# A graph layer on one core: feed-forward steps of the last two tiles get new places, the last tile's own product moves ahead, the last store is split

## The edit

Five edits, all at the end of the program. (1) The FFN steps of the last pair of tiles get slots of their own, given as slots of the pair (0 to 69) and not as slots of a third of it; tile T-1's blocks are slots 35 to 65. The FFN of tile T-3 moves forward by one to six slots, that of T-2 by five to seven on TensorE. (2) The FFN of tile T-2 adds u from `u_g`, where VectorE made it; its store to memory and its load are gone. (3) `own_part`, the bias and the self weight's products of `relations`, runs for the last tile after its block 28, three blocks from its end. (4) The last store, of 106 rows, becomes two, of 96 and 10 rows. (5) The order of the loads and stores at the end follows.

```diff
+def in_pair(at):
+    return tuple(tuple(k * PSLOT + a for a in steps) for k, steps in enumerate(at))
+PE_AT, ACT_AT, DVE_AT, PE_AT_0, ACT_AT_0, DVE_AT_0 = (
+    in_pair(at) for at in (PE_AT, ACT_AT, DVE_AT, PE_AT_0, ACT_AT_0, DVE_AT_0))
+PE_AT_END = (PE_AT[0], (22, 29, 30, 35, 36, 38), (41, 48, 49, 55, 57, 60))
+ACT_AT_END = (ACT_AT[0], (23, 29, 31, 32, 33, 34, 37), (43, 48, 50, 51, 52, 53, 58))
+DVE_AT_END = (DVE_AT[0], (23, 25, 30, 31, 33, 35, 37, 39), (42, 45, 49, 50, 53, 55, 59, 61))
+OWN_AT = TAIL_TB - 3
...
-                if isinstance(p, int) and p == T - 1:
+                if isinstance(p, int) and p >= T - 2:
                     return
                 sp.wait_ge(s["u_out"], stored * 16)
                 sp.dma_start(u_p, u_d[bass.ds(p, 1), :, :].rearrange("o p d -> (o p) d"))\
...
-                    sp.dma_start(out[(T - 1) * P:N, :], o_p[0:TAIL, :]).then_inc(s["out_done"], 16)
+                    for p0, p1 in ((0, TAIL // 16 * 16), (TAIL // 16 * 16, TAIL)):
+                        sp.dma_start(out[(T - 1) * P + p0:(T - 1) * P + p1, :], o_p[p0:p1, :])\
+                          .then_inc(s["out_done"], 16)
...
-            sp_g_and_p(J2 - 1)
+            g_load(T - 2, T)
+            p_load(T - 3, T - 2)
+            p_store(T - 4)
+            p_load(T - 2, T - 2)
+            g_load(T - 1, T)
+            p_store(T - 3)
+            p_load(T - 1, T - 2)
+            p_store(T - 2)
             p_store(T - 1)
...
             def u_part(t):
                 dve.wait_ge(s["w_done"], t + 1)
-                if not isinstance(t, int) or t:
+                if isinstance(t, int) and t == T - 1:
+                    dve.wait_ge(s["p_x1"], T - 1)
+                elif not isinstance(t, int) or t:
                     dve.wait_ge(s["u_out"], t * 16)
...
-                    if isinstance(p, int) and p == T - 1:
-                        dve.wait_ge(s["u_ready"], T)
+                    if isinstance(p, int) and p >= T - 2:
+                        dve.wait_ge(s["u_ready"], p + 1)
                         dve.tensor_tensor(x1, B5[:, 0:D], u_g[:, :], ALU.add).then_inc(s["p_x1"], 1)
...
+            def relations(t):
+
+                if not isinstance(t, int) or t < T - 1:
+                    own_part(t)
                 for h in range(H):
                     pe.wait_ge(s["hi_done"], (QUARTERS * t + 3) * H + h + 1)
...
                     if before and b == 0:
                         relations(t - 1)
+                    if isinstance(t, int) and t == T - 1 and b == OWN_AT:
+                        own_part(t)
```

More of the change, by code:

```diff
@@ L470, in sp_g_and_p @@
                 p_store(p + 2)
-                if not isinstance(j, int) or j < J2 - 1:
-                    g_store(t + 1)
+                g_store(t + 1)
             p_load(0, L1)
@@ L477, in _ @@
                 sp_g_and_p(j)
-            sp_g_and_p(J2 - 1)
+            g_load(T - 2, T)
[6 more added lines that the diff above has]
+            p_store(T - 2)
             p_store(T - 1)
-            sp.wait_ge(s["out_done"], T * 16)
+            sp.wait_ge(s["out_done"], (T + 1) * 16)
             for buf in range(TBUFS):
@@ L814, in g_and_p @@
                     slot = half * TB + b
-                    for k, a in enumerate(at[slot // PSLOT] if slot < PS * PSLOT else ()):
-                        if slot % PSLOT == a:
-                            p_act(p0 + slot // PSLOT, STEPS[k])
+                    for q, steps in enumerate(at):
+                        for k, a in enumerate(steps):
+                            if slot == a:
+                                p_act(p0 + q, STEPS[k])
                     if b in LAST:
@@ L825, in _ @@
                 g_and_p(2 * j + (L1 + 1), 1, PS * j)
-            g_and_p(T - 2, 0, PS * (J2 - 1))
-            g_and_p(T - 1, 1, PS * (J2 - 1))
+            g_and_p(T - 2, 0, PS * (J2 - 1), ACT_AT_END)
+            g_and_p(T - 1, 1, PS * (J2 - 1), ACT_AT_END)
             for k in STEPS:
@@ L1345, in g_and_p @@
                         u_part(t - 1)
-                    for k, a in enumerate(at[slot // PSLOT] if slot < PS * PSLOT else ()):
-                        if slot % PSLOT == a:
-                            p_dve(p0 + slot // PSLOT, STEPS[k])
+                    for q, steps in enumerate(at):
+                        for k, a in enumerate(steps):
+                            if slot == a:
+                                p_dve(p0 + q, STEPS[k])
                     if b - 1 in LAST:
@@ L1357, in _ @@
                 g_and_p(2 * j + (L1 + 1), 1, PS * j)
-            g_and_p(T - 2, 0, PS * (J2 - 1))
-            g_and_p(T - 1, 1, PS * (J2 - 1))
+            g_and_p(T - 2, 0, PS * (J2 - 1), DVE_AT_END)
+            g_and_p(T - 1, 1, PS * (J2 - 1), DVE_AT_END)
             u_part(T - 1)
@@ L1459, in agg, with own_part @@
                 last.then_inc(s["blocks_used"], 1)
-            def relations(t):
+            def own_part(t):
                 pe.wait_ge(s["xg_in"], (t + 1) * 32)
@@ L1563, in p_pe @@
                 if step == "mix":
-                    if isinstance(p, int) and p == T - 1:
-                        pe.wait_ge(s["p_in"], p * 32 + 16)
+                    if isinstance(p, int) and p >= T - 2:
+                        pe.wait_ge(s["p_in"], (T - 2) * 32 + (p - (T - 3)) * 16)
                     else:
@@ L1627, in g_and_p @@
                     agg(t, b, four, place)
-                    for k, a in enumerate(at[slot // PSLOT] if slot < PS * PSLOT else ()):
-                        if slot % PSLOT == a:
-                            p_pe(p0 + slot // PSLOT, STEPS[k])
+                    for q, steps in enumerate(at):
+                        for k, a in enumerate(steps):
+                            if slot == a:
+                                p_pe(p0 + q, STEPS[k])
                     if before and b == 0:
                         relations(t - 1)
+                    if isinstance(t, int) and t == T - 1 and b == OWN_AT:
+                        own_part(t)
             g_and_p(L1, 0, 0, L1 // 4, 0, PE_AT_0, before=False)
@@ L1641, in _ @@
             for place in range(4):
-                g_and_p(T - 4 + place, place % 2, PS * (J2 - 2 + place // 2), T // 4 - 1, place)
+                g_and_p(T - 4 + place, place % 2, PS * (J2 - 2 + place // 2), T // 4 - 1, place,
+                        PE_AT if place < 2 else PE_AT_END)
             p_pe(T - 1, STEPS[0])
```

## The program it belongs to

```python
xn = _layernorm(x)                                    # x: 6250 nodes x 256
x = x + gnn(xn, edges, types) + mix(xn)               # 206250 edges, 16 relations; linear attention
x = x + ffn(_layernorm(x))                            # shared MLP + best 2 of 4 experts

def gnn(x, (src, dst), edge_type, W_rel, W_self, bias):
    xw = jnp.einsum('nd,rdh->nrh', x, W_rel)
    messages = xw[src, edge_type]
    agg = jax.ops.segment_sum(messages, dst, num_segments=6250)
    return relu(agg + x @ W_self + bias)
```

## The kernel as it stood

| what | value |
|---|---|
| time, median of 3 runs | 2268.11 us (2265.7 to 2269.8) |
| profiled execution: span; its own time is not recorded beside it | 2262.1 us |
| TensorE busy | 1968.5 us (87%) |
| GpSimd busy | 1663.8 us (74%) |
| VectorE busy | 1250.0 us (55%) |
| ScalarE busy | 721.2 us (32%) |
| mean granted TensorE clock | 0.960 of full speed |

### Its profile

The page is one execution under the profiler, slowest core; times in us unless marked ns, Lnnn a source line. Parts: engine busy times, 40 slices in busy tenths (PEclk is TensorE's granted clock), DMA queues, the critical chain, the costliest instruction groups (busy, mean ns, idle before and its releaser), DMA issues.

```text
span 2262.1 us, 52981 instructions
## 1 busy us (share of the span) xinstructions
PE 1968.5 (87%) x18196; PEld 1624.3 (72%) x18196; DVE 1250.0 (55%) x4419; ACT 721.2 (32%) x1811; POOL 1663.8 (74%) x1750
## 2 busy tenths in 40 slices
PE   0369888888888889999989999998998999999997
PEld 0247666676666668878878787787887787787786
DVE  6666556546645655555554555564555455455543
ACT  4533223323322322332332333333333233233332
POOL 4677777777777777777777777777777777777771
PEclk9979999999989999999999999999999999999998
DMA  7655445444544444444444444444444444444441
GB/s 244 214 147 154 134 138 146 140 131 145 147 132 142 148 131 127 136 127 119 140 127 120 136 127 123 136 126 122 129 134 123 125 138 122 125 136 124 126 130 29
DMA packets 156393, 305.40 MB, mean 135 GB/s; under 512 B 37042, under 2 KB 99995, under 8 KB 155854
## 3 DMA queue, kind: packets, MB, share of 16 engines
q0 software_dynamic: 80912, 223.59, 34.8%
q1 hardware_dynamic: 73603, 78.44, 10.7%
q10 hardware_dynamic: 1630, 0.04, 0.0%
HBM read 270.00 MB, written 31.96 MB: 133 GB/s over the span
## 4 chain that ended last, share of the span: by engine, by line
PE 49%; POOL 23%; issue 10%; DVE 7%; DMA 7%; ACT 2%; POOLq 0%; DVEq 0%; ACTq 0%; SPq 0%
POOL ring L553 23%; PE bank L1455 13%; PE bank L1474 12%; PE bank L1477 6%; DMA ring<-table,idx_now 5%; PE bank L1469 3%; PE bank L1594 2%; PE bank L1573 2%; PE bank L1497 1%; PE bank L1589 1%; DVE hot L1085 1%; PE bank L1619 1%; PE bank L1608 1%; PE bank L1603 1%; PE bank L1616 1%
## 5 line engine op out<-in xcount | busy, mean ns | idle before, releaser
L553 POOL DMA_INDIRECT ring<-table,idx_now x1675 | 1614.4, 964 | 504.0 <-issue 459.5
L1455 PE MATMUL bank<-hot,ring 128*128 128x256 f16 (+10 forms) x9392 | 780.4, 236 | 135.7 <-DMA ring<-table,idx_now 100.3
L1455 PEld LDWEIGHTS bank<-hot,ring 128*128 128x128 f16 x9392 | 673.3, 99 | 210.7 <-DVE hot L1085 61.6
L1085 DVE TENSOR_SCALAR hot<-iota,key_now,hot_v 128x272 f16<-128x272 f16 (+8 forms) x1711 | 507.9, 350 | 18.8 <-PE bank L1455 3.0
L1474 PE MATMUL bank<-wr,s_hi 128*128 128x256 f16 x3136 | 369.0, 277 | 0.0
L1474 PEld LDWEIGHTS bank<-wr,s_hi 128*128 128x128 f16 x3136 | 313.4, 100 | 56.1 <-issue 9.0
L718 ACT ACTIVATE s_hi<-bank 128x512 f16<-128x512 f32 x392 | 212.1, 593 | 281.9 <-PE bank L1455 278.3
L1106 DVE SCALAR_TENSOR_TENSOR s_lo<-s_hi,bank 128x512 f16<-128x512 f16 x392 | 250.5, 679 | 37.8 <-ACT s_hi L718 37.7
L1477 PE MATMUL bank<-wr,s_lo 128*128 128x256 f16 x1568 | 187.2, 273 | 0.0
L1115 DVE SCALAR_TENSOR_TENSOR u_g<-bank,x_g 128x256 f32<-128x256 f32 x49 | 20.7, 422 | 290.1 <-PE bank L1477 284.5
L1477 PEld LDWEIGHTS bank<-wr,s_lo 128*128 128x128 f16 x1568 | 153.5, 98 | 17.7
(11 more groups left out here) (253 smaller groups left out, 2047.6 us busy)
## 6 DMA issues: line engine op xcount, KB each, us to landing
ring<-table,idx_now POOLq DMA_INDIRECT x1675
work<-table SPq DMA_DIRECT2D x49, 128.0 KB
xnt_d<-work SPq DMA_DIRECT2D x49, 128.0 KB
xnt_g<-xnt_d SPq DMA_DIRECT2D x49, 128.0 KB
q2nt_d<-work SPq DMA_DIRECT2D x49, 128.0 KB
work<-q2nt_d SPq DMA_DIRECT2D x49, 128.0 KB
x_g<-x SPq DMA_DIRECT2D x48, 128.0 KB
u_d<-u_g SPq DMA_DIRECT2D x48, 128.0 KB
```

What stands on the lines that cost most here:

```text
L553: pool.indirect_dma_start(ring[:, b, :], None, own, bass.IndirectOffsetOnAxis(ap=idx_now[:, parity, b:b + 1], axis=0), oob_is_err=False)\
L1085: dve.tensor_scalar(hot[:, b % OH, 0:w], iota16[:, lo * R:hi * R], key_now[:, b:b + 1], hot_v[:, b % BLOCKS:b % BLOCKS + 1], ALU.is_equal, ...
L1455: last = mm(banks[2 * (q % 2) + h][:, (l - q * BANK_N) * R:(r - q * BANK_N) * R], ring[:, b, part * D + h * P:part * D + (h + 1) * P], hot ...
```

## A guess before measuring

It took TensorE's in-order list to bound the last 80 us. Gains of 4.2 us behind the last block, 0.3 from u and 1.2 from the store, less 0.6 of new waits, made 5.1 us: 2263.0 us, range 2260.0 to 2266.5.

## On the chip

Run time stayed within half a per cent, down by 0.30%.

| | before | after |
|---|---|---|
| time, median of 11 runs each | 2265.7 us (2260.32 to 2269.8) | 2257.87 us (2254.87 to 2263.41) |
| ratio, 95% interval | | 0.9970 (0.9962 to 0.9978) |
| profiled execution: span | 2262.1 us | 2255.5 us, own time 2257.06 us |

The kernel is faster by 0.30%, 6.8 us by the ratio (5.0 to 8.6 us by its interval). The median of before, over 11 runs, lies 2.4 us under that of the first three.

The account below looks back on a forecast made before the run.

Parts of the forecast that it names:

- the store: Program end: two evenly spreading stores instead of one of 106 rows, which took 4.4 us, should give back 1.2 us.
- the starting time: Time of the kernel before, 2268.11 us, from which the forecast took its 5.1 us.
- the term of the slots: Last block to last relations: 4.2 us gained, 0.3 us from u added, 0.6 us of new waits set against it.
- the direction: Whole kernel: faster by over 0.2% (below 2263.6 us) 0.56, within 0.2% 0.38, slower 0.06.
- the first term: Between the last block and the last tile's relation products: 9.2 us become about 5.0, so 4.2 us are gained.
- 0.3 us from u: Tile T-2: u's way through memory left TensorE only part of 0.4 us idle; dropping it gains 0.3 us.
- 0.6 us of new waits: Set against the gain: steps of T-3 now stand ahead of the copies and relations of T-2, costing 0.6 us.
- the own product's move: Last tile: own product, 1.47 us at full clock plus some tenths for its bias, moves between blocks; part of the 4.2 us.
- The way to the other side: TensorE, held before T-2's relations by VectorE's gate steps and again at T-2's tighter slots, loses 3 us each: 2269 us.

## Review

### Why the prediction was wrong: the store and the starting time were mis-sized, the term of the slots held

**Main cause.** The kernel is faster (ratio 0.9970, 6.8 us) for two reasons that add up. New slots for the feed-forward steps of the last two tiles' blocks, together with u of tile T-2 (the node's input plus both results) added from its buffer, take the waits and the low clock out of the end of the last tile: from the bias matmul of tile T-2's relations to the first relation product of the last tile it takes 41.45 us instead of 45.68, 4.23 us less. With these two parts alone it was 41.46 us, and the kernel 0.14% faster. Splitting the last store takes the end of the program from 4.40 to 2.30 us, 2.1 us less; with one store in the changed kernel it took 4.80 us.

**The steps that failed.** The forecast took 5.1 us off 2268.11 us and gave 2263.0 us, range 2260.0 to 2266.5; measured were 2257.87 us. Two terms of its sum were mis-sized, the last store and the starting time.

*The store.* "Two stores that spread evenly should give back 1.2 us" was set too low: it is 2.1 us between the two profiles, and 2.5 us with one store put back in the changed kernel. The forecast's own rows had 4.4 us for 106 rows beside 1.89 us for 128 rows, 2.5 us apart; it took half of that without a row for the half. One store of 106 rows kept about a tenth of the DMA engines busy for 3 us; the two stores had them up to nine tenths busy, and all rows were out in 0.6 us. The Trainium skill, in DMA: Bandwidth & Descriptors, under "Why a DMA increments its semaphore by 16 and not by 1", says that a copy's engines are the largest number up to 16 that divides its slowest dimension on both sides; an estimate by that page gives 2 engines for 106 rows, 16 for 96 and 10 for 10. The trace agrees with it: a DMA share of 0.08 over the 4.80 us of the store of 106 rows, 0.18 over the 2.30 us after the split, and beside the rows 2 packets under 512 B before and 26 after, as many as 2, and 16 and 10.

*The starting time.* 2268.11 us was the median of three runs; the kernel before has a median of 2265.7 us over 11. These 2.4 us and the store's 0.9 us are 3.3 of the 5.1 us between forecast and result, and alone put it at 2259.7 us, below the range. Of the other 1.8 us, 0.3 us are the term of the slots (next paragraph) and 0.3 us lie ahead of it in the two profiles. The last 1.2 us are the difference between the medians (7.8 us) and the spans of the two profiles (6.6 us); both lie within the interval of the ratio, 5.0 to 8.6 us, and no cause is shown for them.

**The forecast of the direction and of the first term held.** It said that 9.2 us between the last block and the last relations hold waits and slow matmuls, that l3 (the last FFN step of tile T-2) and the own product (the self weight's products of the last tile) would cost their full-clock time, 3.7 us, between the blocks, and that 1.3 us would be left behind them; with 0.3 us from u and 0.6 us of new waits the net would be 3.9 us. The two profiles show 4.23 us. Before the last block TensorE is busy 3.61 us more and idle 0.65 us more; behind it 0.76 us are left of 9.25.

**The own product's place carries nothing.** The forecast booked the own product's move as part of the gain. Put back behind the mix, it cost nothing: 41.44 us for the same stretch, and the same ratio of 0.9970. Once l3 no longer waits there, TensorE runs at the end of the last tile without a gap and at a granted clock of 1.00, and 1.6 us of matmuls cost 1.6 us in either place.

**u was worth far more than its wait before.** The forecast gave it 0.3 us, the idle time that it had left in the old order, as a term by itself. With the new slots and u through memory TensorE waited 5.81 us for it, ran the next 6.81 us at a granted clock of 0.56, and the kernel was slower than before (ratio 1.0014). The new slots pay only because u no longer goes through memory; neither part has a worth of its own that could be added up. With the old slots, and all else as in the changed kernel, the same stretch took 44.24 us and the relations behind it 11.60 us at a clock of 0.92: up to u that is only 0.5 us less than before, and with the split store the kernel had a ratio of 0.9987.

**The way to the other side did not come.** It was said that VectorE's gate steps could hold TensorE 3 us at the relations of T-2 and 3 us more at the tighter slots. In the changed kernel the waits for VectorE between T-2's relations and the last relations are 0.70 and 0.47 us; a wait of 0.76 us for the gate steps, ahead of the relations, showed in the profile of the kernel with the new slots and u from its buffer alone.

What stays open: how much each single slot carries. The steps of T-3 and T-2 share engines and buffers in one order, so the slots of one tile were not tried without those of the other. The new order of loads and stores at the end was not tried alone either.

### What to carry to other kernels

At the end of a serial list, look for work that waits behind the last block: moving it between blocks saves its waits and its low clock, not its matmul time. Before moving a step ahead, compare its new time with the arrival of each of its inputs, since a transfer that was hidden but for 0.3 us cost 8 us here when its reader moved up. Look at the DMA share over the last store: where it is as low as 0.08, as with 106 rows here, a split into a part that spreads over all DMA engines (96 rows) and a rest can give back some 2 us. Take the starting time from enough runs, since three of them put it 2.4 us too high here.

### What the runs showed of the hardware that was not expected

The last tile's FFN, from u to the last store, took 16.77 us before and after, but 19.00 us with the old slots, 18.96 us with one store put back, 15.75 us with the own product put back (granted clocks 0.77, 0.77, 0.69, 0.68 and 0.89). The changed kernel and the one with a single store have the same instructions up to that store, and still differ by 2.2 us there; TensorE's busy time differs by as much (10.84 against 13.04 us). The others run the same FFN steps. So single profiles differ by some 3 us in a stretch where TensorE has many short waits, by the granted clock (the expert part of the last l3 took 1.91 us in the slower rows, 1.03 us in the fastest). The time at which the stretches begin moves too, from 2184.3 to 2191.2 us over the profiles. A part of the change is better read from the stretch up to the last relations and from the relations, which repeated to 0.02 us in the four kernels with the new slots and u from its buffer.

A wait can cost more than its length: behind the 5.81 us wait for u, 6.81 us ran at a granted clock of 0.56, and the whole loss was 8.25 us. The length of a wait alone does not tell it: in the kernel before, the stretch with waits of 1.00 and 0.60 us for VectorE ran at 0.63, while in the changed kernel a stretch with waits of 1.77 and 1.24 us for gathers (2150 to 2184 us) ran at 1.00. What sets the clock apart in the two is not shown.
